# The router's high and low weight columns in one pass

## What was changed

R1 uses one weight tile in which each slice of 128 features has the nine high columns and then the nine low columns. Two passes per slice, with the high and with the low part of the tokens, give in PSUM nine rows of high-weight sums and nine rows of low-weight sums. ScalarE copies all eighteen rows, and R2 multiplies them by two identities of nine stacked on each other, which turns them and adds the halves. The low x low product is thereby computed as well. The weight tile is read 128 columns wide, as before, so it is padded with 110 columns. PASSES is left as it was.

```diff
-RWW = (KT - 1) * R + P
+RWW = KT * R
+RWPAD = P - 2 * R
...
-        rw_hi = sb("router_hi", [RWW], F32R, scope=phase1)
-        rw_lo = sb("router_lo", [RWW], F32R, scope=phase1)
+        rw = sb("router_hi_lo", [KT * 2 * R + RWPAD], F32R, scope=phase1)
+        rw_halves = rw[:, 0:KT * 2 * R].rearrange("p (k h r) -> p k h r", h=2, r=R)
...
             elif kind == "R1":
                 pe.wait_ge(v_piece, done("V", "T2", a, NC - 1))
                 for k in range(KT):
-                    ks = slice(k * R, k * R + P)
-                    mm = three(pe, b, rw_hi[:, ks], rw_lo[:, ks], xs_hi[:, k, :], xs_lo[:, k, :],
-                               k == 0, k == KT - 1)
+                    both = rw[:, k * 2 * R:k * 2 * R + P]
+                    pe.matmul(b, both, xs_hi[:, k, :], start=k == 0, stop=False)
+                    mm = pe.matmul(b, both, xs_lo[:, k, :], start=False, stop=k == KT - 1)
             elif kind == "R2":
                 pe.wait_ge(a_piece, done("A", "R1", a))
                 for c in range(NC):
-                    mm = pe.matmul(b[:, c * R:(c + 1) * R], lgT[0:R, c * P:(c + 1) * P], ident[0:R, 0:R],
+                    mm = pe.matmul(b[:, c * R:(c + 1) * R], lgT[0:2 * R, c * P:(c + 1) * P],
+                                   route[0:2 * R, R_SUM:R_SUM + R],
                                    start=True, stop=True)
...
             elif kind == "R1":
-                op = act.copy(lgT[0:R, :], b[0:R, :])
+                op = act.copy(lgT[0:2 * R, :], b[0:2 * R, :])
...
-                    act.copy(rw_hi[:, :], rw_raw).then_inc(const_a, 1)
+                    act.copy(rw[:, KT * 2 * R:], xn2[:, 1, RWW:RWW + RWPAD])
+                    act.copy(rw_halves[:, :, 0, :], rw_raw).then_inc(const_a, 1)
...
-                    ve.tensor_tensor(rw_lo[:, :], rw_raw, rw_hi[:, :].bitcast(F32), ALU.subtract).then_inc(const_v, 1)
+                    ve.tensor_tensor(rw_halves[:, :, 1, :], rw_raw, rw_halves[:, :, 0, :].bitcast(F32), ALU.subtract).then_inc(const_v, 1)
...
+    for h in range(2):
+        t[h * R:(h + 1) * R, R_SUM:R_SUM + R] = np.eye(R)
```

More of the change, by code:

```diff
@@ L327 @@
 R_TRI = R_PCOL + 1
-R_W = R_TRI + P
+R_SUM = R_TRI + P
+R_W = R_SUM + R
 def build(nc, x, w_att, w_ffn, w_gu, w_dn, w_router, b_qk, b_v, b_out, t_mask, t_dq, t_dk, t_lam, t_blk, t_ident,
@@ L437, in build @@
         past = sb("page_past", [NG, E], scope=phase1)
-        rw_raw = xn2[:, 1, 0:RWW]
+        rw_raw = xn2[:, 1, 0:RWW].rearrange("p (k r) -> p k r", r=R)
         unused_row = [xn2[:, 2 + i, :] for i in range(SUB)]
@@ L1327, in _ @@
                 pool.memset(unused_row[i], 0.0).then_inc(const_p, 1)
-            pool.dma_start(out=rw_raw, in_=w_router).then_inc(late_in, 16)
+            pool.dma_start(out=xn2[:, 1, 0:RWW + RWPAD], in_=w_router).then_inc(late_in, 16)
             pool.dma_start(out=bv[:, :], in_=b_v.partition_broadcast(P)).then_inc(late_in, 16)
@@ L1463 @@
     rw = np.concatenate([A(L0_ffn_router_weight), A(L0_ffn_shared_gate_w)], 0)
-    w_router = np.zeros((P, RWW), rw.dtype)
-    w_router[:, :KT * R] = rw.T.reshape(KT, P, R).transpose(1, 0, 2).reshape(P, KT * R)
+    w_router = np.zeros((P, RWW + RWPAD), rw.dtype)
+    w_router[:, :RWW] = rw.T.reshape(KT, P, R).transpose(1, 0, 2).reshape(P, RWW)
     b = A(L0_attn_b_qkv)
```

## What the kernel has to compute

```python
x = x + _layernorm(attention(_layernorm(x)))          # 16 heads, decay per head, chunks of 128
h = _layernorm(x)
shared = jnp.einsum('ti,hi->th', silu(h @ sh_gate_w.T) * (h @ sh_up_w.T), sh_down_w)
logits = h @ router_weight.T                           # 8 columns
probs = softmax(logits)
top_v, top_i = jax.lax.top_k(probs, 2)
...
out = out + jax.nn.sigmoid(h @ shared_gate_w.T) * shared   # 1 more column of the same input
x = x + _layernorm(out)
```

## Baseline

| | |
|---|---|
| median of 3 runs | 2143.31 us (2138.61 to 2150.04) |
| the profiled execution | 2150.83 us, span 2149.0 us |
| TensorE (matmul) busy | 1991.3 us, 93% of the span |
| VectorE busy | 1204.6 us, 56% |
| ScalarE busy | 969.1 us, 45% |
| GpSimd busy | 370.3 us, 17% |
| chain that ended last | TensorE 81%, VectorE 7%, issue 4%, DMA 3% |

### One profiled run, no edit

One profiled execution on the slowest core, in us unless ns is written; L12 is line 12 of the kernel. 1 busy time (PEld: TensorE's weight loads), 2 busy tenths in 40 slices (PEclk: granted clock), 3 DMA queues, 4 the chain that ended last, 5 costly groups with the idle time before them and its releaser, 6 DMA issues.

```text
span 2149.0 us, 28704 instructions
## 1 busy us (share of the span) xinstructions
PE 1991.3 (93%) x10192; PEld 1596.2 (74%) x10192; DVE 1204.6 (56%) x2878; ACT 969.1 (45%) x1942; POOL 370.3 (17%) x380
## 2 busy tenths in 40 slices
PE   6787999999989998999999999999999999999994
PEld 4465677777767776767767767777999999999873
DVE  3554664574655574575575556444666666666474
ACT  4332443443443443343354334334666666666452
POOL 2201001001001000100100100201333343333122
PEclk9888999999989999999999999999999999999997
DMA  7985235436236336426435434735899999988596
GB/s 243 359 293 197 92 111 201 159 111 213 97 127 216 111 106 219 142 79 208 156 106 189 133 111 142 250 106 192 225 250 245 246 246 246 245 246 240 137 247 103
DMA packets 145149, 394.53 MB, mean 184 GB/s; under 512 B 17168, under 2 KB 17328, under 8 KB 137840
## 3 DMA queue, kind: packets, MB, share of 16 engines
q0 software_dynamic: 45792, 189.60, 30.7%
q1 hardware_dynamic: 98784, 203.02, 29.4%
q10 hardware_dynamic: 432, 0.07, 0.0%
HBM read 283.96 MB, written 108.67 MB: 183 GB/s over the span
## 4 chain that ended last, share of the span: by engine, by line
PE 81%; DVE 7%; issue 4%; DMA 3%; ACT 2%; SPq 1%; POOL 1%; POOLq 0%; ACTq 0%; DVEq 0%
PE banks L678 23%; PE banks L680 22%; PE banks L679 22%; PE banks L741 4%; DMA xT_lo<-xt_scratch 2%; PE banks L749 2%; PE banks L753 2%; PE banks L853 2%; PE banks L759 1%; PE banks L859 1%; PE banks L707 1%; DVE probsT L1122 1%; DVE pair_stats L1060 1%; SPq L651 1%; POOL out L594 1%
## 5 line engine op out<-in xcount | busy, mean ns | idle before, releaser
L678 PE MATMUL banks<-xT_hi,ffn_gate_up_hi 128*128 128x512 f32 x704 | 303.0, 430 | 29.4 <-DMA xT_lo<-xt_scratch 22.0
L680 PE MATMUL banks<-xT_hi,ffn_gate_up_lo 128*128 128x512 f32 x704 | 282.0, 401 | 0.0
L679 PE MATMUL banks<-xT_lo,ffn_gate_up_hi 128*128 128x512 f32 x704 | 281.0, 399 | 0.0
L678 PE MATMUL banks<-moe_gu_hi,moe_xT_hi 128*128 128x352 f32 x624 | 216.3, 347 | 3.0 <-DVE moe_xT_lo L1281 3.0
L931 ACT COPY q_one_head<-qT 32x128 f32<-32x128 f32 x512 | 151.1, 295 | 119.6 <-PE banks L741 114.2
L680 PE MATMUL banks<-moe_gu_hi,moe_xT_lo 128*128 128x352 f32 x624 | 202.0, 324 | 0.0
L679 PE MATMUL banks<-moe_gu_lo,moe_xT_hi 128*128 128x352 f32 x624 | 201.1, 322 | 0.0
L678 PEld LDWEIGHTS banks<-xT_hi,ffn_gate_up_hi 128*128 128x128 f32 x704 | 135.9, 193 | 80.6 <-issue 22.2
L1274 DVE TENSOR_TENSOR moe_gu_lo<-moe_gu_raw,moe_gu_hi 128x704 fp32r<-128x704 f32 x156 | 135.1, 886 | 99.3 <-ACT moe_gu_hi L988 99.3
L586 POOL DMA_INDIRECT ffn_out<-moe_y,moe_x x78 | 125.3, 1607 | 282.8 <-ACT moe_y L1014 267.6
L679 PEld LDWEIGHTS banks<-xT_lo,ffn_gate_up_hi 128*128 128x128 f32 x704 | 136.3, 194 | 32.2 <-issue 7.4
(11 more groups left out here) (238 smaller groups left out, 4417.0 us busy)
## 6 DMA issues: line engine op xcount, KB each, us to landing
ffn_w_raw<-w_ffn SPq DMA_DIRECT2D x176, 384.0 KB, 3.2
att_w_hi<-att_w_split SPq DMA_DIRECT2D x112, 256.0 KB, 3.6
att_w_lo<-att_w_split SPq DMA_DIRECT2D x112, 256.0 KB, 4.5
x_normed_by_expert<-x_normed POOLq DMA_DIRECT2D x26, 771.0 KB, 17.5
moe_x<-x_normed_by_expert SPq DMA_DIRECT2D x78, 257.0 KB, 5.5
x_in<-x SPq DMA_DIRECT2D x32, 256.0 KB, 4.5
x<-x SPq DMA_DIRECT2D x32, 256.0 KB, 5.1
out<-x POOLq DMA_DIRECT2D x32, 256.0 KB, 2.7
```

The costliest lines, as they stand in the source:

```text
L678: pe.matmul(out_ap, l_hi, r_hi, start=start, stop=False)
L679: pe.matmul(out_ap, l_hi, r_lo, start=False, stop=False)
L680: return pe.matmul(out_ap, l_lo, r_hi, start=False, stop=stop)
```

## Timing with the edit

New time over old: 0.9960, so close to no change.

The changed kernel takes 2137.84 us (median of 9 runs, 2130.26 to 2139.78); the kernel before, in the runs beside it, 2145.13 us (9 runs, 2138.61 to 2152.82). The ratio is 0.9960 with a 95% interval of 0.9946 to 0.9974, or 8.6 us less (5.6 to 11.6). The medians differ by 7.3 us.

What follows compares the result with a forecast made beforehand. TensorE was taken to set the pace of the router's stage. Four passes fewer in each of eight blocks save 7.5 us, of which 6.3 is kept: 2143.3 - 6.3 = 2137 us, range 2129 to 2146.

Steps and rivals of the forecast that it cites:

- the 6.3 us of the forecast: Saving at the eight routers expected to reach the end: about 6 to 7 us of 7.5, taken as 6.3 us.
- The price of a pass: In block 0's router, twelve passes from 152.65 to 155.45 us: 0.233 us of TensorE's time each, not 0.39.
- No cost for the added rows: In the router's copy and turning products, 18 rows in place of 9 add nearly nothing.
- a part of the saving would be lost in waits: In TensorE's stage, idle about 70 us, time saved just before a wait is spent waiting; about 6 to 7 us kept.
- the 7.5 us: Four passes removed per block at 0.233 us, 0.93 us, times eight blocks.
- the first wait: TensorE's wait for VectorE's probabilities, 27.2 us in 13 waits, which might take in saved time.
- the second: TensorE's wait for the transfer of the transposed input, 22.0 us in 16 waits, which might take in saved time.
- The other side: At TensorE, shifted arrivals lengthen the transposed input's wait by half, 11 us: about 2147 us; slower by over 0.5% 0.06.

## Review

### Why the prediction was right, and where a step of it missed

The prediction was 2137 us, range 2129 to 2146, and the kernel took 2137.84 us against 2145.13 before, ratio 0.9960 (0.9946 to 0.9974). That the two times agree to 1 us is in part luck: the forecast stood on a median of 2143.31 us for the kernel before, which came out as 2145.13 us over more runs, and the saving was larger than the 6.3 us of the forecast by about as much.

**The cause.** The kernel is faster because TensorE runs 32 passes of 512 columns fewer, in a stage that TensorE bounds, at 0.23 us each. With four passes put back per block and everything else of the change kept, the ratio to the kernel before was 0.9995 (0.9987 to 1.0004); with the low-weight passes left out of the kernel before, and none of the stacking, it was 0.9957 (0.9942 to 0.9972). So the count of passes is the whole effect within the error, and the stacked form is free: it is what lets the count fall without leaving a product out.

**The price of a pass.** The prediction took 0.233 us from the distance of starts, not the 0.39 us that an instruction shows. With 96 passes more than before, the kernel took 21.9 us more (18.0 to 25.8), 0.228 us for each. By the 0.39 us it would have been 37 us. The Trainium skill, "TensorE: Matmul & The Clock Gate", section "Back-to-back issue gap", gives N / 2.4 + 2.5 ns, 216 ns for 512 columns, as the isolated gap of a single matmul at full clock, and 131 ns for each matmul in a sustained stream. The trace has 231 to 233 ns between the router's passes, each with a weight load of its own, and the measurement is what counts.

**No cost for the added rows.** The prediction said that 18 rows in place of 9 in the copy and in the turning product cost nothing. The product's median stayed at 252 ns, its weight load's at 187 ns, the copy's at 577 ns.

**The step that missed: a part of the saving would be lost in waits.** The prediction kept 6.3 of the 7.5 us, on the ground that TensorE's next wait, for VectorE's probabilities or for the transposed input, would take in the rest. The changed kernel shows 8.6 us (5.6 to 11.6) by ratio and 7.3 us by medians, the first wait went from 27.2 to 27.0 us and the second from 22.0 to 22.8 us. The second was 19.4 to 21.8 us in the four other kernels, whose routers had 4 to 24 passes, and in no order of the passes, so a change of 0.8 us says nothing. TensorE's idle time as a whole was 157.7 us before and 157.0 us after. In the three stretches between two routers in which the clock was full in both traces, the router's 3 x 0.95 = 2.85 us came out as 2.74 us. The discount of 1.2 us has no support in the runs; it is also smaller than they can exclude. Only when the router was cut further, to four passes, was the step smaller: 0.76 us in place of 0.93 between blocks 3 and 4, and 12.0 us (9.0 to 15.0) below the kernel before where 15.0 would be full value. There a wait did begin, and one that the prediction didn't name: the weight load behind the router waited for ScalarE's copy of an earlier product, and the pass took 0.33 us in place of 0.23, in six blocks. That is 0.6 us; whether the rest of the shortfall is more than noise stays open.

**What the two traces would have told wrongly.** Their spans differ by 11.9 us, 4.4 us more than the passes can give. Two stretches hold the surplus. From block 4 to 5 the changed kernel was 3.31 us shorter, 2.4 us more than its passes; there the clock of the kernel before had fallen to a mean of 0.69 after a dip in TensorE's work. A kernel with the twelve passes put back kept its clock at 1.00 through a similar dip and took 165.59 us there, the kernel before 168.84 us. The changed kernel took 165.53 us; its own clock fell for a shorter time, which used up what its passes gave there. The routed experts, in which nothing was changed, were another 2.4 us shorter, 521.00 us in place of 523.40; with 24 passes per block they took 519.74 us, so the passes are not the reason. That both parts are chance of one execution and not of the new form is argued and not shown, as no kernel was traced twice: the kernel before with only its low-weight passes left out, which has nothing of the new form, took 165.83 us from block 4 to 5 and 520.74 us in the experts.

**The other side.** A wait for the transposed input that grows by half, to 33 us, was named as the strongest way to a slower kernel. It grew by 0.8 us. The 2147 us that the prediction worked out for this way lay just outside its own range, 2129 to 2146 us.

### What to carry to other kernels

Where TensorE bounds a stage, a pass removed is worth the distance between two starts, and here nearly all of it reached the end, until so few passes were left that the next piece's weight load had to wait for a copy. A weight tile with few used columns costs a pass as dear as a full one (0.231 us with 18 used columns of 128, 0.233 us with 128): put high and low columns side by side, and let a later small product that is needed anyway add the halves. To judge a change of a third of a per cent, don't subtract two spans; put the removed passes back, or many times as many, and compare stretches with the same granted clock.

### What the runs showed of the hardware

The clock that TensorE was granted after much the same dip of work differed between two executions: with 3.51 us busy of 6 it came to 0.69, 0.74, 0.83 and 0.89 in four slices of 6 us, with 1.2 GHz (0.50) and 2.4 GHz (1.00) both seen in windows of 3 us, and with 3.08 us busy of 6 in a kernel of the same pass count it stayed at 1.00. The 19 runs of the kernel before, 2141.82 to 2150.32 us, have mean clocks of 0.976 for the fastest and 0.972 for the slowest, though three others at 0.976 took 2144.36 to 2146.07 us. This spread is as large as the gain measured here.
